# Splitting each adjacency block's load into two transfers in a two-layer graph attention kernel

## What was changed

Each of the first 254 blocks is loaded by two transfers instead of one. The first brings tiles 0 and 1 of each partition, the second tiles 2 and 3: 4 KB a partition and 512 KB each, read at a pitch of 8 KB. Both raise the same semaphore by 16, and VectorE waits for 32 a use. The last two blocks, the slots, their order and all waits of SyncE stay as they are.

```diff
+PARTS = 2
...
                 if n < WHOLE:
-                    sp.dma_start(raw_block(n), adj[c, b].rearrange("p t w -> p (t w)")).then_inc(adj_landed[slot], 16)
+                    for part in range(PARTS):
+                        tiles = slice(part * GROUP // PARTS, (part + 1) * GROUP // PARTS)
+                        sp.dma_start(raw_block(n)[:, tiles.start * CW:tiles.stop * CW],
+                                     adj[c, b, :, tiles].rearrange("p t w -> p (t w)")).then_inc(adj_landed[slot], 16)
...
                 if n < WHOLE:
-                    dve.wait_ge(adj_landed[raw_slot(n)], 16 * slot_uses[n])
+                    dve.wait_ge(adj_landed[raw_slot(n)], 16 * PARTS * slot_uses[n])
```

## What the kernel has to compute

```python
# layer 0: weights depend on the source node alone
h = jnp.tanh(x @ W + b); inp = x @ W; e = (h @ a)[:, 0]
scores = jnp.where((adj > 0) & valid[None, :], e[None, :], -1e30)
w = jnp.where(mask, jnp.exp(scores - max(scores)), 0.0)
x = layernorm(x + (w / sum(w)) @ inp)
# layer 1: leaky-ReLU attention
h = x @ W1; e = (h @ a[:D])[:, None] + (h @ a[D:])[None, :]
e = jnp.where(e > 0, e, 0.01 * e)
attention = softmax(jnp.where(adj > 0, e, -1e12), axis=1)
x = layernorm(x + elu(attention @ h))
```

## Where the time went without the edit

| | |
|---|---|
| median of 3 runs | 939.08 us (937.67 to 939.11) |
| profiled execution, first to last instruction on the slowest core (core 4) | 928.0 us |
| the same on cores 0 to 7 | 925.8, 911.0, 923.9, 911.7, 928.0, 912.1, 925.8, 916.5 us |
| busy: TensorE, VectorE, GpSimd, ScalarE | 811.5, 704.0, 300.3, 209.1 us |
| DMA: moved, mean rate over the span | 278.34 MB, 300 GB/s |
| share of the slices of the page in which the 16 DMA engines were busy 90% or more | 30 of 40 |
| chain of work that ended last: TensorE, DMA, VectorE | 33%, 33%, 29% |
| in it: loads of the blocks | 32% |

### Its profile

One profiled execution on the slowest core, in us unless ns is written; L12 is line 12 of the kernel. 1 busy time (PEld: TensorE's weight loads), 2 busy tenths in 40 slices (PEclk: granted clock), 3 DMA queues, 4 the chain that ended last, 5 costly groups with the idle time before them and its releaser, 6 DMA issues.

```text
span 928.0 us, 12026 instructions; the slowest of 8 cores (911.0 to 928.0 us)
## 1 busy us (share of the span) xinstructions
PE 811.5 (87%) x4599; PEld 349.5 (38%) x4680; DVE 704.0 (76%) x1290; ACT 209.1 (23%) x365; POOL 300.3 (32%) x189
## 2 busy tenths in 40 slices
PE   6866998999888899898989889898989989898984
PEld 2632343433333343333333334333333333334354
DVE  0599768797876768676886768788686866788898
ACT  4534884111101121110111111110112111111123
POOL 0268004353240232334131333314132232324244
PEclk9987999999999999999989999999999999999997
DMA  8948899999998999999998999999999999999600
GB/s 264 339 138 276 276 328 337 341 343 317 322 332 280 339 311 330 335 306 332 313 336 298 323 316 330 348 315 352 295 334 314 331 333 344 329 324 344 248 1 24
DMA packets 44330, 278.34 MB, mean 300 GB/s; under 512 B 5232, under 2 KB 6640, under 8 KB 11760
## 3 DMA queue, kind: packets, MB, share of 16 engines
q1 hardware_dynamic: 43408, 277.37, 89.3%
q10 hardware_dynamic: 864, 0.20, 0.1%
HBM read 277.02 MB, written 0.52 MB: 299 GB/s over the span
## 4 chain that ended last, share of the span: by engine, by line
PE 33%; DMA 33%; DVE 29%; issue 4%; POOL 0%; ACT 0%; DVEq 0%; ACTq 0%
DMA raw<-adj 32%; PE psum L473 17%; DVE masks L884 12%; PE psum L545 6%; DVE late L1019 5%; PE psum L480 3%; PE psum L511 2%; PE psum L406 2%; DVE y L924 2%; DVE stats L898 2%; DVE rows L891 1%; PE psum L504 1%; PE psum L552 1%; DVE raw L1006 1%; DVE late L982 1%
## 5 line engine op out<-in xcount | busy, mean ns | idle before, releaser
L473 PE MATMUL psum<-masks,rows 128*128 128x512 bf16 x2005 | 495.7, 389 | 83.6 <-DVE masks L884 63.6
L884 DVE TENSOR_SCALAR masks<-raw,wg 128x2048 bf16<-128x2048 int32 (+1 forms) x250 | 340.8, 1372 | 90.2 <-DMA raw<-adj 79.2
L1152 POOL TENSOR_TENSOR late<-own,late 128x512 bf16<-128x512 fp8e4 x112 | 199.0, 1785 | 493.2 <-DVE late L1006 493.2
L473 PEld LDWEIGHTS psum<-masks,rows 128*128 128x128 f16 x2048 | 187.0, 99 | 329.8 <-DVE masks L884 85.0
L545 PE MATMUL psum<-late 128*128 128x512 bf16 x411 | 111.1, 385 | 4.5 <-POOL late L1152 1.7
L480 PE MATMUL psum<-masks,w_cols 128*32 128x512 bf16 x1024 | 103.8, 395 | 1.6
L1006 DVE SCALAR_TENSOR_TENSOR late<-es_bc,neg_ed,own 128x512 bf16<-128x512 f32 x112 | 89.5, 799 | 0.9 <-issue 0.7
L1019 DVE SCALAR_TENSOR_TENSOR late<-late,factors,psum 128x512 f32<-128x512 f32 x84 | 57.8, 741 | 39.8 <-PE psum L552 39.7
L480 PEld LDWEIGHTS psum<-masks,w_cols 128*32 128x32 f16 x1024 | 26.3, 93 | 112.9 <-issue 112.9
L674 ACT ACTIVATE own<-masks 128x2048 fp8e4<-128x2048 bf16 x32 | 59.5, 1908 | 17.1 <-DVE masks L884 17.0
L545 PEld LDWEIGHTS psum<-late 128*128 128x128 f16 x448 | 38.6, 99 | 45.7 <-issue 16.4
(11 more groups left out here) (155 smaller groups left out, 605.1 us busy)
## 6 DMA issues: line engine op xcount, KB each, us to landing
raw<-adj SPq DMA_DIRECT2D x242, 1024.0 KB, 10.4
late<-adj SPq DMA_DIRECT2D x10, 1024.0 KB, 12.7
own<-xT SPq DMA_DIRECT2D x16, 256.0 KB, 9.1
x_in<-x SPq DMA_DIRECT2D x16, 256.0 KB, 11.2
raw<-adj SPq DMA_DIRECT2D x8, 256.0 KB, 8.9
masks<-adj SPq DMA_DIRECT2D x1, 1024.0 KB, 12.8
rows<-adj SPq DMA_DIRECT2D x1, 1024.0 KB, 15.0
out<-masks SPq DMA_DIRECT2D x1, 256.0 KB, 2.3
```

The lines of the kernel that those rows point to most:

```text
L473: nc.tensor.matmul(psum[:, SUM0[c % 2]], rows[:, b * GROUP + t, part], mask[:, t * CW:(t + 1) * CW], start=(b == 0 and t == 0 and part == ...
L884: nc.vector.tensor_scalar(masks[:, n % MASKS, part], raw_block(n)[:, part], 0.0, mask_w[:, b:b + 1], ALU.is_gt, ALU.mult).then_inc(masks_r ...
L1152: nc.gpsimd.tensor_tensor(mask1(c, s, 1), own[:, half, c * CT + t], mask1(c, s, 0), ALU.subtract).then_inc(mask_d_ready, 1)
```

## Measured

Slower: a run takes 5.2% more time than it did.

| | before | after |
|---|---|---|
| device time, median | 938.38 us | 986.47 us (982.91 to 988.43) |
| ratio to before, 95% interval | | 1.0525 [1.0485, 1.0565] |
| profiled execution, span of the slowest core | 928.0 us (core 4) | 986.6 us (core 0) |
| spans of the other cores | 911.0 to 925.8 us | 966.1 to 982.5 us |

The change cost 5.25%, 48 us. All eight cores are slower in the profiled execution, by 40 to 71 us each. The kernel before was traced in an execution that was faster than its timed ones: device times of these kernels lie 1.8 us above the span (988.43 against 986.6 us), which would make it about 930 us in place of 938. So the spans differ by 58.6 us, and the times by 48.1.

A forecast was written before the change was run, and what follows sets the result against it. The prediction took the loads to set the pace, their rate more likely limited by memory that cores share. It summed 939.1 + 0 (issues) - 3 (finer turns) = 936.0 us, range 923 to 951.

The forecast's parts named there:

- What bounds the kernel: Through most of the run, loads set the pace: DMA engines busy 96 to 99% from 120 us, at 324 to 331 GB/s.
- The additional issues are free: On SyncE, 254 more issues of 0.33 us, 83 us in all, fit into its 743.4 us of waiting: 0 us.
- Small pieces don't hold the stream back: In the block loads, small pieces by themselves don't seem to slow the stream: features 326 GB/s, whole blocks 335, quartered blocks 417.
- The second window: Late in the loads, quartered blocks, 2 KB at a pitch of 8 KB, came at 417 GB/s once other cores had finished loading.
- Finer turns help the slower core of a pair by 3 us: Cores 4 and 5, ending at 928.0 and 912.1 us: finer turns may return a fifth of those 16 us, about 3 us.
- The strongest way to the other side: Block stream: half rows fetched less well, about 1.3% of some 790 us, giving 949 us; slower by over 0.2%: chance 0.33.

## Looking back

### Why the prediction was wrong

The main cause: half of each partition's 8 KB is read by one transfer and half by the other, so each transfer reads 4 KB pieces at a pitch of 8 KB (the step in memory from one partition's piece to the next), and pieces read in that pattern are delivered more slowly. With the rows padded so that the pitch is 12 KB, and the pieces, transfers and destinations unchanged, the ratio to the kernel before fell from 1.052 [1.0413, 1.0627] to 1.0121 [1.0066, 1.0177] on the same chip: about 4.0 of the 5.2 points, 977.38 against 940.21 us. The undisturbed piece takes 159 ns in both; the mean fell from 202.5 to 196.7 ns, so the whole difference is in disturbed pieces. One transfer a block on the padded rows took 0.9994 [0.9932, 1.0056] times the time before, so the padding brings nothing by itself. With each half laid out without a hole (pitch 4 KB) two transfers took 1.0167 [1.008, 1.0255] times the time before, on another chip. That it isn't the holes is shown by the padded layout, which has larger ones. What the runs show is the dependence on the pitch: the mean 4 KB piece of two transfers took 206.5 and 202.5 ns at 8 KB (two traces), 197.9 ns at 4 KB and 196.7 ns at 12 KB. Nor did a larger pitch by itself lengthen pieces as much. The features are read at a pitch of 32 KB; in the changed kernel their mean piece between 12 and 16 us was 105.7 ns over an undisturbed 84, 1.26 times as long, while the split blocks' pieces from 24 to 44 us took 226.0 ns over 159, 1.42 times. On the padded rows the blocks' pieces took 199.9 ns, 1.26 times (means of the cores). Why the pitch of 8 KB costs what it does stays open.

Step by step:

- **What bounds the kernel: right.** Loads set the pace. Before, the DMA engines were busy 96 to 99% of the middle of the run; after, VectorE waited 167.0 us for blocks in place of 79.2, and the chain was held by DMA for 41% of the span in place of 33%.
- **The additional issues are free: right.** They were put at 83 us on SyncE, to fit into 743.4 us of waiting. They took 0.43 us each at the median, and 615.0 us of waiting for slots were left. Nor did the number of transfers show a price beyond the intervals: with 4 KB pieces one transfer a block took 1.0115 times the time before, two transfers on the same layout 1.0167, and two at a pitch of 12 KB 1.0121. The 254 ends add 2.3 us of engine time.
- **Small pieces don't hold the stream back: wrong.** This is the step that failed. It put 4 KB pieces at a pitch of 8 KB at nothing, on the word of two windows of 4 us that don't stand for it. The features have 2 KB pieces, but at a pitch of 32 KB and for the first 20 us only; they came at 326 GB/s against 335 on one core, but at 319 against 338 over all eight (whole blocks from 24 to 44 us), 5.6% less. The second window, taken for quartered blocks at 417 GB/s, was misread: 348 of these GB/s were 8 KB pieces of whole blocks and 64 the quarters' 2 KB pieces, which even undisturbed bring no more than 16 x 2048 / 84 = 390 GB/s. And by then the neighbour, core 5, had loaded the last piece of its blocks (at 860.5 us of its span; cores 0, 2 and 6 loaded until 870 to 872 us), so most of the disturbance was gone in which the cost arises: core 4's 8 KB pieces took 311.9 ns in that window, against 386.6 ns from 600 to 800 us, and in the changed kernel the 4 KB pieces of core 0 took 166.6 ns from 922 to 926 us, when core 1 had no more to load, against 202.4 ns from 600 to 800 us. With all cores loading, 4 KB pieces at a pitch of 8 KB came at 297 to 306 GB/s in place of 324 to 331.
- **What a smaller piece costs by itself: left out of the sum.** The trace of the kernel before would have given an estimate: its undisturbed pieces take 309 ns for 8 KB and 84 ns for 2 KB. A line through both has 75 ns for each 2 KB and 9 ns for each piece, which makes 159 ns for 4 KB, the median that was then measured. So 32,512 more pieces cost 9 ns each, 18.3 us over 16 engines. Measured with the pitch out of the way, engine time grew from 787.3 to 799.5 us, 12.2 us, and the kernel took 1.0121 times the time before.
- **Finer turns help the slower core of a pair by 3 us: no sign of it.** The two cores of the four pairs were 14.8, 12.2, 15.9 and 9.3 us apart before and 16.7, 12.8, 9.0 and 14.6 us after, 13.1 and 13.3 on average.
- **The strongest way to the other side: right in kind, too small by a factor of four.** It said that half rows are fetched less well and put it at 1.3%, 949 us, from two short windows. The measured loss was 5.25%: about 1.2 points for two transfers of 4 KB pieces and 4.0 for the pitch. The range ended at 951 us.

Not every microsecond is settled. Between the changed kernel and the padded one on the same chip, engine time differs by 823.1 - 799.5 = 23.6 us, but the kernel by 37.2 us. From 240 to 800 us the DMA share was 0.964 in the one and 0.982 in the other (mean of the cores), so much of the rest is time in which engines had no piece; whether they waited for the slowest of the 16 to end a block before its slot came free was not tried. Nor was it tried whether the loss is there with one core alone.

### What to carry to other kernels

When a stream that keeps the DMA engines busy (96 to 99% here) is split into several transfers, look at what each transfer then reads: a piece that covers half of each 8 KB step cost 4% here. Lay the halves out apart, or pad the row, and measure both. In a trace, divide the packets by size and read the median and the mean apart: as long as most pieces are undisturbed, the medians of two sizes give the fixed cost of a piece, and the mean above the median is what disturbance adds, which a window after the neighbour has finished hardly shows (here 311.9 ns over a median of 309, where it was 386.6 ns from 600 to 800 us). Count the packets of each size in a short window before saying which loads it stands for. Before counting on small pieces being harmless, look for the same size at the same pitch with all cores loading; without such a row, the range has to be wide on the slow side.

### What the runs showed of the hardware

- A piece took a fixed 9 ns beside its bytes: undisturbed, 84 ns for 2 KB, 159 ns for 4 KB, 309 ns for 8 KB, which is 75 ns for each 2 KB and 9 ns more. At 8 KB that is 16 x 8192 / 309 = 424 GB/s for 16 engines, near the 417 GB/s that core 4 reached, mostly with 8 KB pieces, when core 5 had no more to load; with all cores loading (240 to 800 us) the mean piece took 389.3 ns.
- Loading 64 partitions at a time, 8 KB each, instead of 128 made the median piece 565 ns, and the kernel took 1240.56 us, 1.3347 times the time before. From 400 to 600 us core 0 brought 229 GB/s at a DMA share of 1.02; from 240 to 800 us the mean of the cores was 241.1 GB/s in place of 329.4. The cause is open: a run that interleaves the partitions of the two transfers was not made.
- A core's loads ran faster once those of its neighbour had ended. Before, cores 4 and 5 brought 327 and 336 GB/s from 600 to 800 us, 663 together, and core 4 rose to 417 GB/s once core 5 had no more to load. From 858 to 862 us (each core's own span) core 6 brought 368 GB/s while core 7 still brought 327; cores 0 and 2 brought 418 and 408 GB/s, with 4 and 33 GB/s on cores 1 and 3. From 862 to 866 us core 7 brought 14 GB/s and core 6 410. The windows of cores 4 and 5:

```profile
core 4: us, PE busy (x) PEld busy (x) DVE busy (x) ACT busy (x) POOL busy (x), PEclk, DMA share, GB/s
600.00:800.00 200.00, 180.82 (x1003) 74.08 (x1021) 153.06 (x280) 27.10 (x66) 55.05 (x34) 0.98 0.97 327
...
core 5: us, PE busy (x) PEld busy (x) DVE busy (x) ACT busy (x) POOL busy (x), PEclk, DMA share, GB/s
600.00:800.00 200.00, 186.11 (x1050) 76.13 (x1048) 159.80 (x272) 27.84 (x65) 63.95 (x36) 0.99 0.99 336
```
